# Splitting layer 2's gathered B matrices once, 128 rows wide, by way of DRAM

### What is the reference?

```python
x = x + _L0_cond_ref(...)   # x W.T + 2 * sum over experts of gates * (x A_e.T) B_e.T, two of 8 experts by softmax
x = x + _L1_cond_ref(...)   # x W.T + b + 2 * (x A[slot]) B[slot], a slot for each sequence
def lora_add(base, inp, A, B):                      # layer 2, F = 1376, a slot for each sequence
    t = jnp.einsum('bri,bni->bnr', A[layer_idx][lora_indices], inp)
    return base + jnp.einsum('bor,bnr->bno', B[layer_idx][lora_indices], t) * SCALE
gate = lora_add(jnp.einsum('bnh,fh->bnf', x, W_gate), x, A_gate, B_gate)
up = lora_add(jnp.einsum('bnh,fh->bnf', x, W_up), x, A_up, B_up)
act = jax.nn.silu(gate) * up
down = lora_add(jnp.einsum('bnf,hf->bnh', act, W_down), act, A_down, B_down)
...
x = x + _L3_cond_ref(...)   # (x B[slot].T) A[slot].T
```

### What was edited?

The gathered B tiles are read from DRAM once as 128 rows of 2,816 columns, split in two halves of 1,408 columns by ScalarE and VectorE, and written back as a high and a low array; `gs` then has four buffers, loaded already split. The two splits stand among the work on layer 1's x of the first half. The mask of the first adapter t, and its stack, stand ahead of the T3 splits. In layer 0 the gates of the first half are transposed ahead of the second half's logits, and one split of x moves into a wait.

```diff
+B2_COLS = NF * PR * GS // P
...
-        gs = at("gs", 160, 2 * GS, F32R).rearrange("p (s n) -> p s n", s=2)
-        gs_raw = at("gs_raw", 168, 2 * GS, F32).rearrange("p (s n) -> p s n", s=2)
+        gs = at("gs", 160, 4 * GS, F32R).rearrange("p (s n) -> p s n", s=4)
+
+        b2_lo, b2_hi = at("b2_lo", 168, B2_COLS, F32), at("b2_hi", 96, B2_COLS, F32)
...
+        b2_parts = nc.dram_tensor("b2_parts", (2, NF, PR, GS), F32).ap()
...
             def load_gs(f):
...
+                if f < 4:
+                    sp.wait_ge(b2_hi_put, 16)
+                    sp.wait_ge(b2_lo_put, 16)
                 else:
-                    sp.wait_ge(gs_lo, f - 1)
+                    sp.wait_ge(up1_part, f - 3)
                 for q in range(4):
-                    sp.dma_start(gs_raw[quad(q), f % 2, :], b2_dram[f, :, :]).then_inc(gs_in[f % 2], 16)
+                    sp.dma_start(gs[quad(q), f % 4, :].bitcast(F32), b2_parts[q // 3, f]).then_inc(gs_in[f % 4], 16)
...
+            sp.wait_ge(b2_gathered, BATCH * 16)
+            sp.wait_ge(block_done, 2 * KD)
+            sp.wait_ge(b0_lo, 1)
+            sp.wait_ge(a1_placed, 1)
+            sp.dma_start(b2_lo, wide(b2_dram)).then_inc(b2_in, 16)
             load_wgu(1)
+            sp.wait_ge(b2_hi_done, 2)
+            sp.dma_start(wide(b2_parts[0]), b2_hi).then_inc(b2_hi_put, 16)
+            load_wgu(2)
+            sp.wait_ge(b2_lo_done, 2)
+            sp.dma_start(wide(b2_parts[1]), b2_lo).then_inc(b2_lo_put, 16)
             load_gs(0)
             load_gs(1)
...
             pe.wait_ge(x0_lo, 2 * KD)
+            h_of(1, 0)
+            transpose_gates(0)
             logits(1)
-            transpose_gates(0)
-            h_of(1, 0)
+            h_of(1, 1)
             transpose_logits(1)
-            h_of(1, 1)
             h_of(1, 2)
...
             def gate0_adapter(f):
-                pe.wait_ge(gs_lo, f + 1)
+                pe.wait_ge(gs_in[f % 4], 64 * (f // 4 + 1))
...
# ScalarE
+            def split_b2(i):
+                sc.wait_ge(b2_in, 16)
+                c = slice(i * B2_COLS // 2, (i + 1) * B2_COLS // 2)
+                hi(b2_hi[:, c].bitcast(F32R), b2_lo[:, c]).then_inc(b2_hi_done, 1)
...
+            gated(0)
             copy_logits(1)
-            gated(0)
             gating(1)
...
             split_x(2, [0, 1])
+            split_b2(0)
+            split_b2(1)
             split_w(1)
             split_x(2, [2, 3])
             stack_t(3)
-            split_gs(0)
-            split_gs(1)
...
+            stack_tgu(0)
             split_operand("T3_0")
             split_operand("T3_1")
-            stack_tgu(0)
             split_operand("T2_0")
...
# VectorE
                 v.scalar_tensor_tensor(hg, bank[2 + h][:], SCALE0, gates_t, ALU.mult, ALU.mult).then_inc(hg_done, 1)
+                if h == 1:
+                    lo_x(0, 0)
                 ve.wait_ge(hg_hi, h + 1)
...
             split_w(0)
+            add_x(2, 2)
             lo_x(2, 0)
-            add_x(2, 2)
             lo_x(2, 1)
+            split_b2(0)
+            add_x(2, 3)
+            mask_t(3, SCALE1)
+            lo_x(2, 2)
+            lo_t(3)
+            lo_x(2, 3)
             split_w(1)
-            add_x(2, 3)
-            lo_x(2, 2)
-            mask_t(3, SCALE1)
-            lo_x(2, 3)
-            lo_t(3)
-            split_gs(0)
-            split_gs(1)
+            split_b2(1)
             add_x(3, 0)
             add_x(3, 2)
...
             split_operand("B22_1")
+            mask_tgu(0)
             sum_x("T2_1")
+            sum_x("T4_0")
+            lo_tgu(0)
+            sum_x("T4_1")
             split_operand("T3_0")
             split_operand("T3_1")
-            mask_tgu(0)
-            sum_x("T4_0")
-            sum_x("T4_1")
-            lo_tgu(0)
...
-                    split_gs(f + 1)
```

More of the change, by code:

```diff
@@ L175, in build, with wide @@
         b2_dram = nc.dram_tensor("b2_tiles", (NF, PR, GS), F32).ap()
+        b2_parts = nc.dram_tensor("b2_parts", (2, NF, PR, GS), F32).ap()
+        def wide(tiles):
+            flat = tiles.rearrange("f r n -> (f r n)")
+            return flat.rearrange("(p n) -> p n", p=P)
         bdn_dram = nc.dram_tensor("b2_down", (PR, 2 * NP * D), F32).ap()
@@ L190, in build @@
         wgu_in = [sem(f"wgu_in{s}") for s in range(2)]
-        gs_in = [sem(f"gs_in{s}") for s in range(2)]
+        gs_in = [sem(f"gs_in{s}") for s in range(4)]
+        b2_in, b2_hi_done, b2_lo_done, b2_hi_put, b2_lo_put = (
+            sem(n) for n in ("b2_in", "b2_hi_done", "b2_lo_done", "b2_hi_put", "b2_lo_put"))
         dn_in = [sem(f"dn_in{s}") for s in range(3)]
@@ L217, in build @@
             sem(n) for n in ("tgu_done", "tgu_masked", "tgu_hi", "tgu_lo"))
-        s13_ready, s2_ready, s_ready, w_hi, w_lo, gs_hi, gs_lo = (
-            sem(n) for n in ("s13_ready", "s2_ready", "s_ready", "w_hi", "w_lo", "gs_hi", "gs_lo"))
+        s13_ready, s2_ready, s_ready, w_hi, w_lo = (
+            sem(n) for n in ("s13_ready", "s2_ready", "s_ready", "w_hi", "w_lo"))
         p1_done, p5_done, p7_done, p6_done = (sem(n) for n in ("p1_done", "p5_done", "p7_done", "p6_done"))
@@ L384, in _ @@
             for f in range(2, NF):
-                load_wgu(f)
+                if f > 2:
+                    load_wgu(f)
                 load_gs(f)
@@ L587, in b_of @@
                     c = ((h * NP + p) * 2 + g) * P
-                    return gs[:, f % 2, c:c + P]
+                    return gs[:, f % 4, c:c + P]
                 return lora_out(bank_of(which, f), b_of, tgu_stack[:, h, g], True)
@@ L863, in stack_tgu @@
                 if h == 0:
-                    sc.wait_ge(block_done, 2 * KD)
+                    sc.wait_ge(b2_lo_put, 16)
                 else:
@@ L886, in split_operand @@
                     sc.wait_ge(block_done, 4 * KD)
+                if name == "B12_0":
+                    sc.wait_ge(b2_hi_put, 16)
                 hi(split_of(name)[0], raw_of(name)).then_inc(split_hi, 1)
@@ L950, in split_act @@
                 elif m == 1:
-                    sc.wait_ge(gs_lo, NF - 1)
+                    sc.wait_ge(up1_part, NF - 1)
                 elif m == 2:
@@ L1017, in _ @@
             silu_0(1)
-            split_gs(2)
             silu_1(1)
@@ L1025, in _ @@
                 keep_s7(f)
-                if f + 1 < NF:
-                    split_gs(f + 1)
-                else:
+                if f + 1 == NF:
                     split_dn(0)
@@ L1203, in sum_x @@
                     ve.wait_ge(agu_placed, 1)
+                if name == "T1_0":
+                    ve.wait_ge(b2_hi_put, 16)
                 ve.wait_ge(x_added, added(3, int(i) + 2 * (what != "T1")))
@@ L1215, in split_w, with split_b2 @@
                 lo(ws[:, s, 1], wraw[:, s, 1:8].rearrange("p j n -> p (j n)"), ws[:, s, 0]).then_inc(w_lo, 1)
[L1217 to L1220, removed]
+            def split_b2(i):
+                ve.wait_ge(b2_hi_done, i + 1)
+                c = slice(i * B2_COLS // 2, (i + 1) * B2_COLS // 2)
+                lo(b2_lo[:, c], b2_lo[:, c], b2_hi[:, c]).then_inc(b2_lo_done, 1)
             def u2_of(f):
@@ L1305, in _ @@
             gated(1)
-            for o in range(KD):
+            for o in range(1, KD):
                 lo_x(0, o)
```

### What did one profiled run look like?

The page is one execution under the profiler, slowest core; times in us unless marked ns, Lnnn a source line. Parts: engine busy times, 40 slices in busy tenths (PEclk is TensorE's granted clock), DMA queues, the critical chain, the costliest instruction groups (busy, mean ns, idle before and its releaser), DMA issues.

```text
span 284.5 us, 4213 instructions
## 1 busy us (share of the span) xinstructions
PE 274.7 (97%) x1333; PEld 226.5 (80%) x1333; DVE 210.1 (74%) x298; ACT 135.6 (48%) x201; POOL 147.8 (52%) x230
## 2 busy tenths in 40 slices
PE   7999999999979999999999999999999999999993
PEld 5676787888868778888888888888888888888881
DVE  2784989799996499969976886867649559655372
ACT  4753243543368736653654554525266345433232
POOL 0144897446320387699767443308699753444200
PEclk9999999999999999999999999999999999999999
DMA  6976823742700022663342433004962321324003
GB/s 172 380 203 192 195 89 106 215 137 67 205 6 0 0 76 82 163 165 89 88 149 96 136 90 116 3 0 108 253 172 97 96 91 37 111 56 168 0 0 147
DMA packets 18815, 32.41 MB, mean 114 GB/s; under 512 B 5354, under 2 KB 7018, under 8 KB 18410
## 3 DMA queue, kind: packets, MB, share of 16 engines
q1 hardware_dynamic: 17898, 30.65, 36.8%
q0 software_dynamic: 896, 1.51, 2.3%
HBM read 29.53 MB, written 4.85 MB: 121 GB/s over the span
## 4 chain that ended last, share of the span: by engine, by line
PE 65%; DVE 14%; ACT 4%; issue 2%; DVEq 0%
PE bank L424 18%; PE bank L425 18%; PE bank L426 18%; PE bank L436 5%; PE bank L443 4%; DVE xc L1076 2%; ACT tgu_stack L821 2%; DVE x_sum L1143 2%; DVE gs L1076 2%; DVE t_raw L1076 1%; DVE x_sum L1145 1%; DVE ws L1076 1%; DVE w_split L1076 1%; DVE t_own L1156 1%; DVE xb L1076 1%
## 5 line engine op out<-in xcount | busy, mean ns | idle before, releaser
L1512 POOL TENSOR_TENSOR s<-s,s 128x512 f32<-128x512 f32 x11 | 19.3, 1759 | 48.0 <-ACT s L925 48.0
L425 PE MATMUL bank<-actv,dns 128*128 128x512 f32 x88 | 34.5, 392 | 0.0
L424 PE MATMUL bank<-actv,dns 128*128 128x512 f32 x88 | 34.5, 392 | 0.0
L426 PE MATMUL bank<-actv,dns 128*128 128x512 f32 x88 | 34.3, 389 | 0.0
L1076 DVE TENSOR_TENSOR dns<-dn_raw,dns 128x512 fp32r<-128x512 f32 x22 | 15.9, 722 | 20.8 <-ACT dns L821 20.7
L1438 POOL TENSOR_TENSOR wraw<-wraw 128x256 f32<-128x256 f32 x33 | 29.0, 894 | 0.9
L821 ACT ACTIVATE dns<-dn_raw 128x512 fp32r<-128x512 f32 x22 | 13.8, 628 | 29.8 <-PE bank L426 22.2
L1076 DVE TENSOR_TENSOR ws<-wraw,ws 128x1792 fp32r<-128x1792 f32 x11 | 23.4, 2126 | 1.1 <-ACT ws L821 1.1
L1076 DVE TENSOR_TENSOR gs<-gs_raw,gs 32x1024 fp32r<-32x1024 f32 x11 | 22.3, 2033 | 0.5 <-ACT gs L821 0.3
L1486 POOL CAST adn<-adn_raw 128x64 fp32r<-128x64 f32 x22 | 8.8, 402 | 25.3 <-PE bank L436 25.3
L821 ACT ACTIVATE ws<-wraw 128x1792 fp32r<-128x1792 f32 x11 | 18.7, 1699 | 1.9 <-PE bank L443 1.9
(11 more groups left out here) (189 smaller groups left out, 758.2 us busy)
## 6 DMA issues: line engine op xcount, KB each, us to landing
wraw<-in_w SPq DMA_DIRECT2D x22, 256.0 KB, 3.1
gs_raw<-b_tiles SPq DMA_DIRECT2D x44, 128.0 KB, 2.8
dn_raw<-in_w SPq DMA_DIRECT2D x22, 256.0 KB, 2.7
x_sum<-in_xt SPq DMA_DIRECT2D x8, 256.0 KB, 6.6
out_t<-x_sum SPq DMA_DIRECT2D x8, 256.0 KB, 2.3
b_tiles<-in_l2b SPq DMA_DIRECT2D x8, 176.0 KB
w_raw<-in_w SPq DMA_DIRECT2D x4, 256.0 KB, 6.4
w_raw<-in_w SPq DMA_DIRECT2D x1, 1024.0 KB, 8.8
```

What stands on the lines that cost most here:

```text
L424: nc.tensor.matmul(psum, w_hi_, x_hi_, start=start, stop=False, skip_group_check=True)
L425: nc.tensor.matmul(psum, w_hi_, x_lo_, start=False, stop=False, skip_group_check=True)
L426: return nc.tensor.matmul(psum, w_lo_, x_hi_, start=False, stop=stop, skip_group_check=True)
L1512: nc.gpsimd.tensor_tensor(s5, s5, s7, ALU.add).then_inc(s57_done, 1)
```

### How long did it take before?

| | |
|---|---|
| median of 3 runs | 287.21 us (286.08 to 287.26) |
| profiled execution, its own time | 286.43 us |
| its span | 284.5 us |
| PE busy | 274.7 us (97%) |
| DVE, ACT, POOL busy | 210.1, 135.6, 147.8 us |
| granted TensorE clock, mean share of full speed | 0.999 |
| splits of `gs` on DVE, 11 of them | 22.3 us |

### What happened to the run time?

Slower: a run takes 0.52% more time than it did.

The change makes the kernel slower by half a per cent: 287.61 us median (286.44 to 289.34, 19 runs) against 285.90 us for the kernel before beside it (284.76 to 288.29). The ratio is 1.0052, 95% interval 1.0034 to 1.0071. The prediction was 285.1 us, made from the three runs of the kernel before that were then known (median 287.21 us). Each ratio is taken over the executions in the chip's faster state, so it need not equal the quotient of the medians.

The account below looks back on a forecast made before the run. TensorE was taken to bound the kernel, idle only in three short waits behind VectorE. Net 0.7 to 1.5 us plus 0.6 to 0.8 gave 1.3 to 2.3, some 2 with small delays: 285.1 us, range 283.6 to 287.3.

Parts of the forecast that it names:

- The step that failed: Layer 1's x: 5.16 us of splitting becomes two subtractions over 128 rows; block (3,2)'s sum then waits for TensorE, little gained.
- The risk that was named: B tiles through DRAM: if 1,408 KB took 16.5 us, tiles in near 89, first adapter late, about 289.5 us.
- The wait before the first T1 product: TensorE's 1.5 us wait for the first adapter's mask should go, the mask coming some 1.9 us sooner.
- What was to be given back at the second stack: ScalarE's T3 splits move behind the first stack's copies, later work follows in order: up to 0.8 us of gain lost.
- net gain of 0.7 to 1.5 us: First adapter mask coming sooner, less up to 0.8 us given back on ScalarE: 0.7 to 1.5 us gained.
- TensorE's two waits of 0.4 us: Earlier gate transposes and an x split put into a wait should end most of both: 0.6 to 0.8 us gained.
- the splits leaving the loop: Gate/up loop: splits of the B matrices were hidden behind TensorE issuing without a break, so removing them alone brings nothing.

### Why was the prediction wrong?

The forecast was a gain of about 2 us, from 287.21 to 285.1 us, with 0.61 for faster; measured was 287.61 us against 285.90, ratio 1.0052 (1.0034 to 1.0071).

**Main cause.** SyncE works through its list of transfers in order. The change put the one wide read of the B tiles, and its wait for the last gather, ahead of the load of layer 2's weight block 1. That block was issued 3.9 us later (51.78 against 47.90 us) and took up to 6.6 us to land, against 5.3 in the kernel before. GpSimd's sums of it, ScalarE's split of it and, behind that in ScalarE's list, two splits of layer 1's x came late one after the other; VectorE stood idle for 2.92 us and started on the second half's x at 71.46 us. With this one load put back ahead of the wide read, and nothing else changed, the kernel took 284.53 us: ratio 0.9965 (0.9933 to 0.9997) in place of 1.0052. VectorE's work on the second half's x then started at 69.50 us. The Trainium skill, page "DMA: Bandwidth & Descriptors", section "Queues, rings and completion order", says that each DMA engine takes a queue's descriptors in ring order; the traces agree: behind the 1,408 KB read, on whose data ScalarE started at 57.61 us, the block was there by 58.93 us; put ahead of it, the block was there by 53.59 us and the read by 58.88.

**The step that failed.** The prediction took the replacement of 5.16 us of splitting by two wide subtractions as harmless and soon done, after which the sum of block (3,2) "then waits for TensorE". Blocks (3,0) and (3,2) are layer 1's results for the second half that VectorE adds to x first. The prediction costed only the work on VectorE. What VectorE's list waits for had moved: the sums of both began at 71.46 us, when TensorE had the two blocks ready some 3 us before. Even with weight block 1 put back they began at 69.50 us, 1.8 us after TensorE had finished them, so in neither kernel did this sum wait for TensorE. A later weight block 1 is not among the prediction's terms at all. The trace of the kernel before did show weight block 1's load and what followed from it, GpSimd's sums at 53.82 us and ScalarE's split at 57.17 us; the diff showed the new place of the load. The two were not put together.

**The risk that was named was the right path but the wrong place.** The slow side was to be the transfers through DRAM themselves, with 16.5 us for 1,408 KB. The two writes took 5.7 us each, and TensorE has no wait for these tiles in the trace. The delay came from the read in front of another load.

**The wait before the first T1 product.** T1 is one of the sums of x that layer 2 multiplies. TensorE's wait of 1.5 us in front of it was to go, since VectorE now masks the first adapter's t ahead of one sum and two splits. It went: 1.5 us before, none after. The stack of the first adapter began 1.5 us sooner, not 1.9, mostly because VectorE's work on the second half's x itself started 0.3 us later.

**What was to be given back at the second stack**, the stack of the second adapter's t, was sized too low: up to 0.8 us, measured 1.5 us, and 2.0 us where weight block 1 came first. So the net gain of 0.7 to 1.5 us at these two places was none. ScalarE's T3 splits do stand behind the first stack, as forecast. On top of that, four splits of T2 and T4, later sums of x, on VectorE took 4.12 us in place of twice 1.29: GpSimd summed weight block 3 over them at 88 to 92.4 us, a block whose load had moved behind the first tiles of B; before, these sums had ended at 79.8 us. With these sums held until the second mask the four splits took twice 1.29 us again and the wait for the stack was gone in the trace, though the median hardly moved (287.33 us, ratio 1.0042, 1.0013 to 1.0072); in the traced execution TensorE waited 3.1 us for ScalarE's copies of the first products' sums instead.

**Layer 0.** TensorE's two waits of 0.4 us were to end with the new order, for a gain of 0.6 to 0.8 us. TensorE reached layer 1 1.2 us sooner in the traces. The new order alone on the kernel before took 285.18 us against 285.97, ratio 0.9978 (0.9955 to 1.0002): about the size forecast, if not certain. With weight block 1 put back, the traced way from layer 1 to the second stack took 48.05 us, just as in the kernel before, so as far as the traces go, what that kernel gains comes from this order.

**The loop.** That the splits leaving the loop bring nothing held: VectorE's work fell by 17.3 us, and from the second stack's first use to the end the trace has 189.3 us in a changed kernel whose clock held there, and 189.2 before.

**What stays open.** The clock fell to the lower level after the wait for the second stack, and that last stretch was 1.3 us longer in the trace. With six spare matmuls in that wait the clock stayed up there in the trace, and the kernel still took 287.93 us, ratio 1.0068 (1.0034 to 1.0101). So this fall does not explain the slowdown by itself. How the loss divides between VectorE's idle time, its meetings with GpSimd and falls of the clock elsewhere was not separated; a kernel with weight block 1 first and both of GpSimd's sums out of the way was not tried.

### What carries over to other kernels?

Before a transfer is put into an in-order queue, list what is issued behind it, and follow the next load to the engine that needs it last: the cost of a slow or waiting DMA is paid by its successors. A saving of 17 us on an engine that does not set the time bought nothing that these runs show, while one load issued 3.9 us late decided between faster and slower. Where the lists of VectorE and GpSimd meet, a moved load also moves the time at which they collide.

### What did the runs show of the hardware?

In these traces VectorE and GpSimd hold each other up for longer than one instruction. A split of 0.68 us on VectorE took 3.02 us, from 73.59 us, while GpSimd summed weights in one trace, and 0.69 us where these sums were held back; in the trace of the changed kernel it was GpSimd's sum that took 2.92 us at 74.14 us, against 0.75 us in the other, and VectorE went on. The same place so falls out either way from kernel to kernel. The Trainium skill, page "SBUF — State Buffer", section "SBUF: two separate sides", says that whichever of the two starts first gets the port pair that they share for its whole instruction, as an exclusive lock, and the other fully blocks. The traces agree in that one of the two took over 2 us longer; they differ in that the slow split's record begins at 73.59 us, ahead of the first sum at 73.93, and that it went on for nearly 2 us after this sum had ended at 74.68.

In these traces the length of a single wait does not decide whether TensorE's clock falls. In the kernel after, behind 1.5 us of idle time at 94.3 us, the matmuls of 512 columns came 0.43 us apart for some 3 us, the 1.2 GHz level, where they had come 0.23 us apart. The same 1.5 us at 82.7 us in the kernel before, and 2.0 us at 91.9 us with weight block 1 first, left the granted clock at 1.00. The Trainium skill, page "TensorE: Matmul & The Clock Gate", section "Wait — 56ns, not 53.3ns?", gives 426.7 ns from start to start for 512 columns at the lower level; the 0.43 us of the trace agrees. Among the 19 runs of the changed kernel, the four with the highest mean clock (0.999 or 1.000) took 286.44 to 286.82 us, and the three with the lowest (0.985 or 0.986) 288.91 to 289.34 us. Even those four lie above the 285.90 us of the kernel before, so the clock is not the whole loss; whether it is a cause of the rest or goes along with longer waits is not shown.
